# Packing the int4 quantization pieces of a fused layer into other token groups

**Profile.** How to read it: one execution, slowest core, us unless ns; L and a number is a source line. 1 busy time by engine, 2 the same in 40 slices (tenths; PEclk the granted TensorE clock), 3 DMA queues, 4 the chain that set the end, 5 groups by cost and what they waited for, 6 DMA issues and landing times.

```text
span 1009.2 us, 11956 instructions; the slowest of 8 cores (982.6 to 1009.2 us)
## 1 busy us (share of the span) xinstructions
PE 774.6 (77%) x3184; PEld 323.8 (32%) x3184; DVE 471.7 (47%) x786; ACT 289.6 (29%) x627; POOL 45.8 (5%) x82
## 2 busy tenths in 40 slices
PE   1255979797797979605898989878988988888772
PEld 0012423233332424201332434333443434343331
DVE  0525244566574948885436161454226142424443
ACT  2241332341423233305413101002332433333331
POOL 1000000000000000000010000100010101010111
PEclk9568979797988979956898878777999999998996
DMA  8804842040404313426132223683434324231334
GB/s 161 261 1 159 150 109 43 42 105 1 105 7 98 42 64 63 77 84 214 43 100 77 82 96 95 230 284 117 157 107 152 127 86 158 105 106 62 126 126 166
DMA packets 39030, 110.64 MB, mean 110 GB/s; under 512 B 3349, under 2 KB 14872, under 8 KB 34488
## 3 DMA queue, kind: packets, MB, share of 16 engines
q1 hardware_dynamic: 18104, 64.73, 19.4%
q0 software_dynamic: 20864, 45.16, 18.6%
HBM read 92.11 MB, written 29.36 MB: 120 GB/s over the span
## 4 chain that ended last, share of the span: by engine, by line
PE 60%; DVE 13%; DMA 10%; issue 10%; ACT 5%; DVEq 1%; SPq 0%; ACTq 0%; POOL 0%; POOLq 0%
PE psAV L1142 14%; PE psS L1028 11%; PE psV L485 9%; PE psK L451 8%; PE psQ L779 6%; PE psF L813 4%; DMA kst<-wkT 3%; DVE lad_a L526 2%; DVE lad_b L520 2%; DMA kst<-xfm 2%; PE T L379 2%; PE psT L1125 1%; PE T L406 1%; DMA kT_h<-kst 1%; ACT sq L369 1%
## 5 line engine op out<-in xcount | busy, mean ns | idle before, releaser
L1142 PE MATMUL psAV<-v_res,ptb 128*128 128x512 bf16 x544 | 150.3, 383 | 21.5 <-ACT ptb L1131 12.0
L485 PE MATMUL psV<-wvb,xg 128*128 128x512 bf16 x512 | 123.7, 407 | 11.1 <-DVE wvb L263 11.1
L1131 ACT COPY ptb<-psT 128x128 bf16<-128x128 bf16 x272 | 70.7, 266 | 174.9 <-PE psT L1125 172.8
L451 PE MATMUL psK<-xg,wkb 128*128 128x512 bf16 x512 | 114.5, 382 | 0.0
L1028 PE MATMUL psS<-k_res,qtile 128*128 128x512 bf16 (+1 forms) x240 | 67.2, 446 | 29.6 <-DVE scores L1042 22.3
L1142 PEld LDWEIGHTS psAV<-v_res,ptb 128*128 128x128 bf16 x544 | 51.8, 97 | 91.7 <-issue 67.6
L485 PEld LDWEIGHTS psV<-wvb,xg 128*128 128x128 bf16 x512 | 52.4, 103 | 88.3 <-issue 36.4
L1028 PE MATMUL psS<-kbuf,qtile 128*128 128x512 bf16 (+1 forms) x336 | 76.7, 394 | 2.5 <-DMA kbuf<-kT_h 2.5
L1161 DVE SCALAR_TENSOR_TENSOR outsb<-psAV,invl,fft 128x512 f32<-128x512 f32 x16 | 12.0, 750 | 141.7 <-PE psT L1125 80.0
L813 PE MATMUL psF<-weff,xga 128*128 128x512 bf16 x256 | 66.9, 429 | 9.2 <-DVE ffst L829 9.2
L451 PEld LDWEIGHTS psK<-xg,wkb 128*128 128x128 bf16 x512 | 49.7, 98 | 64.2 <-issue 6.4
(11 more groups left out here) (100 smaller groups left out, 826.0 us busy)
## 6 DMA issues: line engine op xcount, KB each, us to landing
kbuf<-kT_h SPq DMA_DIRECT2D x21, 1024.0 KB, 6.7
kT_h<-kst SPq DMA_DIRECT2D x8, 1024.0 KB, 7.5
ff_h<-ffst POOLq DMA_DIRECT2D x16, 512.0 KB, 3.0
fft<-ff_h POOLq DMA_DIRECT2D x16, 512.0 KB, 7.0
xrt<-xrows POOLq DMA_DIRECT2D x16, 512.0 KB, 8.0
out<-outsb POOLq DMA_DIRECT2D x16, 512.0 KB, 3.2
xg<-xfm POOLq DMA_DIRECT2D x7, 1024.0 KB, 10.4
w<-wker SPq DMA_DIRECT2D x12, 512.0 KB, 8.6
```

The source lines that it names most:

```text
L451: P.op("T", lambda e, g=g, dc=dc, cc=cc: e.matmul(psK[dc % 2][:, :], wkb[:, :].rearrange("p (a x) -> p a x", a=NCH)[:, cc, dc * 128:(dc + ...
L485: P.op("T", lambda e, g=g, tt=tt, h=h, cc=cc: e.matmul(psV[tt % 2][h][:, :], xg[g % 3][:, cc * G1 + tt * 128: cc * G1 + (tt + 1) * 128], w ...
L1131: ptb_ev[kc] = P.op("S", lambda e, kc=kc: e.copy(out=ptb[kc % 3][:, :], in_=psT_[kc % 2][:, :]), waits=wv, inc=chS)
L1142: av_lastk[kc] = P.op("T", lambda e, si=si, kc=kc, h=h, nk=nk: e.matmul(psAV[si % 2][h][:, :], ptb[kc % 3][:, :], v_res[:, kc * C + h * 51 ...
```

**Old kernel.**

- time before, median of 2: 1016.64 us (1011.24 to 1022.05)
- the profiled execution's own time: 1010.69 us
- its span, slowest core (core 7): 1009.2 us
- spans of the cores: 982.6 to 1009.2 us
- mean granted clock, core 0 / core 7: 0.882 / 0.858
- busy: TensorE / VectorE / ScalarE: 774.6 / 471.7 / 289.6 us

**Task.**

```python
xn = _layernorm(x, axis=-1)
# attention
q = einsum('btc,dc->btd', xn, Wq); k = einsum('btc,dc->btd', xn, Wk); v = einsum('btc,dc->btd', xn, Wv)
qk = where(causal, einsum('bqd,bkd->bqk', q, k) * 1024**-0.5, -inf)
att = einsum('bqk,bkd->bqd', softmax(qk), v)
# feed-forward
scale = max(abs(kernel)) / 7.0
w = clip(round(kernel / scale), -8.0, 7.0) * scale
y = einsum('bsd,df->bsf', xn, w) + bias + (xn @ a) @ b
out = x + att + y
```

**Change tried.** Both tables are edited. Piece 3 goes from g = 5 to g = 4, pieces 4 and 5 from g = 6 to g = 5, pieces 6 and 7 from g = 7 to g = 6; the loads are queued to fit. The pieces' own work is the same.

```diff
-    quant_sched = {2: [0], 3: [1], 4: [2], 5: [3], 6: [4, 5], 7: [6, 7]}
-    qdma_sched = {3: [2], 4: [3], 5: [4], 6: [5], 7: [6, 7]}
+    quant_sched = {2: [0], 3: [1], 4: [2, 3], 5: [4, 5], 6: [6, 7]}
+    qdma_sched = {3: [2], 4: [3], 5: [4, 5], 6: [6, 7]}
```

**Effect.** The kernel now needs 1.0% less time.

| | before | after |
|---|---|---|
| median of all runs, us | 1011.71 (26 runs) | 1001.55 (27 runs) |
| profiled run: span of the slowest core, us | 1009.2 | 986.7 |
| profiled run: mean span of cores 0 to 5, us | 988.6 | 979.3 |

The ratio of after to before is 0.9899, with a 95% interval of 0.9867 to 0.9932: the kernel became about 10 us faster (1011.71 x 0.0101 = 10.2). Both kernels have slow executions, in which some cores run at a lower clock (in five of the kernel after, of 1001.7 to 1003.3 us, cores 6 and 7 alone, at 0.856 to 0.863): the medians are over all executions, the ratio over the others.

What follows compares the result with a forecast made beforehand. The bound was taken to be a ring between TensorE and VectorE: 17.2 us lost, 33.4 us gained, 16.2 us net, less 1 to 3 us, about 14 us off 1016.6. Forecast 1001 us, range 991 to 1011 us.

Steps and rivals of the forecast that it cites:

- each extra piece costs its 16.7 us less the 8.1 us: In two stage 1 groups, added VectorE work exceeds its idle time, delaying mean and deviation 8.6 us each, 17.2 us in all.
- the final block sets the start of stage 2: Stage 2's normalization waits for the K store issued behind the last four pieces; two fewer pieces gain 33.4 us.
- the store and all behind it move up by 16.2 us: At the end of stage 1, the last piece ends at 433.9 instead of 450.1 us, and the K store follows.
- 1 to 3 us aside for the clock: Deduction from the gain for TensorE's lower clock in two groups and for 2 MB weight loads coming closer together.
- possible near 448 us, level with the store: At stage 2's start, TensorE's broadcast near 448 us and the store's landing near 447.6 us, neither eating much gain.
- The clock: In two groups TensorE's pause grows from about 5 to about 14 us; paused groups run at 0.88, unpaused stretch at 0.98.
- The strongest way to the other side: VectorE's delay counts fully, the store lands late in weight-load traffic, half the 33.4 us returns: about 1018 us.

**Why the prediction was right, and where 4 us went.**

The main cause of the result: of the last four quantization pieces, which held up stage 2 while TensorE stood idle for 33.8 us, two were taken out (33.4 us of VectorE work), and the price was two earlier groups that each became about 9 us longer. The last piece ends 15.2 us earlier on core 7 (434.86 against 450.05 us), the normalization that opens stage 2 starts 11.2 us earlier, and the kernel is 1.01% faster (interval 0.68% to 1.33%), about 10 us. The price and the gain were each measured alone: longer groups with the final block left as it was made the kernel 1.56% slower, a shorter block without longer groups 1.96% faster.

- The forecast time was 1001 us, 14 us below a median of 1016.6 us. The median of the kernel after was 1001.55 us, but that of before, over 26 runs, was 1011.71 us. The gain is thus about 10 us, not 14: the direction and the mechanism were right, and the size was 4 us too large. That 1001 and 1001.55 agree is luck: a starting point 5 us too high made up for a gain 4 us too large.
- The forecast that each extra piece costs its 16.7 us less the 8.1 us for which VectorE had been idle, 17.2 us in all: right in kind, 1.3 us too small. The groups went from 44.5 and 44.4 to 53.5 and 53.9 us, together 18.5 us. The 8.1 us were read in the group ahead of the two that the change fills; in those two VectorE had idled 7.6 and 7.5 us, and 33.4 - 7.6 - 7.5 = 18.3 us. With two pieces done twice and the final block left alone the last write of the weight came 17.7 us later and the kernel took 1.56% longer (interval 0.88% to 2.25%).
- The forecast that the final block sets the start of stage 2: right, though not to the full size. With the rounding (eight of ten operations) left out of the last two pieces and no group longer the kernel was 1.96% faster and the normalization came 20.1 us earlier. Not the full 27.6 us of omitted work came back: VectorE then waited for the rows of the last piece (5.05 us on core 0), so that the last write came 22.1 us earlier, and the store of K took 14.7 us instead of 12.7.
- The step that was mis-sized is the flight of the last store of K. The prediction let "the store and all behind it move up by 16.2 us", and so took the store to last 13.7 us as before. Its issue moved up by 15.2 us on core 7; the flight became 17.8 us (mean of the cores: 12.7 before, 17.3 after), and only 11.2 us arrived. The prediction had set 1 to 3 us aside for the clock and for the loads of weights coming closer together, but had not looked at who else issues then: a 1 MB load of x for a later block, bound to TensorE's progress, moved 19.5 us later and met the store and the second half of Wq within a microsecond. With that one load held back until the store had landed, the store took 12.2 us in the mean and the normalization came 3.1 us earlier than in the changed kernel, at a ratio of 0.9835 to before.
- The broadcast was forecast as possible near 448 us, level with the store. It ended at 450 us, and it is the next bound of the normalization: both kernels that took the store off the path, by the later load of x or by queueing the store ahead of Wq, started the normalization on the broadcast and gained 3.1 and 3.3 us there, no more. At the start of the attention 1.6 and 2.5 us were left, and that they are faster than the changed kernel as a whole is not shown: the intervals of the ratios overlap. The load of the second half of Wq, whose cast the next sums and the Q matmuls wait for, is close to the path as well: with the store queued first it still took 16.1 us on core 7, and the first Q matmul started no earlier.
- The clock: the granted mean of the long groups fell from 0.88 to 0.82, as feared, but TensorE's busy time per group stayed at 38 us. The idle times explain 18.3 of the groups' 18.5 us. What the clock can have cost TensorE is about 1 us behind the last broadcast of stage 1, where it was busy for 52.0 us at a granted 0.92 instead of 51.0 us at 0.94; with the longer groups this made its first sums of stage 2 come 19.5 us later and not 17.2.
- The strongest way to the other side, in which half of the block's gain is lost to the store in the traffic, is what happened in kind, at 4 to 5 us instead of 17, and it was a load of x that did it, not one of weights.

**What to carry to other kernels.**

When work on an engine off the bottleneck is spread over a loop, price each place by the engine's idle time in that very place: a piece of 16.7 us in a gap of 7.6 us cost 9.0 us, a piece in an exposed tail costs all of it. So moving from the tail paid although both places were over-full. Then look at which transfers are tied to the work that moves earlier and which to the work that moves later, here VectorE's block and TensorE's projections: the two may meet. Here, holding the others back or queueing the store first brought the normalization 3 us earlier, of which 1.6 and 2.5 us were left at the start of the next stage.

**What was not expected of the hardware.**

A third transfer of 1 MB, issued within a microsecond of a load of 2 MB and a store of 1 MB, lengthened both: the store of K from 13.7 to 17.8 us and the load of the second half of Wq from 11.4 to 15.1 us on core 7, with a mean DMA share of 0.90 in that stretch. With the load of x held back the store took 11.6 us and the load of Wq 9.5 us on the same core. The added load is issued by GpSimd, the other two by SyncE; a queue of its own did not keep it apart.

The Trainium skill, in DMA: Bandwidth & Descriptors, section Issuing engines are not separate DMA queues, says that DMAs started from several engines save only the time of starting them. The traces agree: the load that GpSimd issued and the store that SyncE issued took time from each other, 17.8 against 11.6 us for the store with and without it.
